# Idle value bank taken also directly behind its last use, down products of tiles 0 to 8 two steps later, weight turns moved off the changes of pairs

**Profile.** How to read it: one execution, slowest core, us unless ns; L and a number is a source line. 1 busy time by engine, 2 the same in 40 slices (tenths; PEclk the granted TensorE clock), 3 DMA queues, 4 the chain that set the end, 5 groups by cost and what they waited for, 6 DMA issues and landing times.

```text
span 1083.8 us, 21067 instructions
## 1 busy us (share of the span) xinstructions
PE 954.7 (88%) x7706; PEld 393.8 (36%) x7706; DVE 846.4 (78%) x1418; ACT 685.4 (63%) x1388; POOL 311.7 (29%) x335
## 2 busy tenths in 40 slices
PE   3588798999999999999989999999989998898575
PEld 2223233333333434343433333343434343343342
DVE  7777789898887888777777879687877888635886
ACT  2146567776776766767666767676666766766543
POOL 3011333333221413231322324141323233334232
PEclk9999999999999999999999999999999999999777
DMA  7971333232792221123932221216822020000001
GB/s 148 130 213 58 87 103 77 57 92 55 168 114 61 70 58 44 43 60 91 136 67 54 60 69 31 69 34 133 122 49 61 4 54 26 1 11 1 11 2 39
DMA packets 157231, 74.89 MB, mean 69 GB/s; under 512 B 111096, under 2 KB 142920, under 8 KB 157128
## 3 DMA queue, kind: packets, MB, share of 16 engines
q1 hardware_dynamic: 155240, 67.70, 29.4%
q0 software_dynamic: 1760, 5.77, 1.9%
q10 hardware_dynamic: 128, 0.07, 0.0%
HBM read 43.28 MB, written 4.19 MB: 44 GB/s over the span
## 4 chain that ended last, share of the span: by engine, by line
PE 44%; DVE 39%; issue 8%; ACT 5%; POOL 3%; DMA 0%; SPq 0%; DVEq 0%; ACTq 0%; POOLq 0%
DVE mch L1181 18%; PE ps L951 13%; PE ps L925 8%; PE ps L972 6%; PE ps L868 6%; PE ps L995 3%; DVE ff L1088 3%; PE ps L873 2%; DVE ff L1084 2%; ACT pr L686 1%; DVE upd L1224 1%; DVE hmax L1277 1%; DVE ff L1081 1%; POOL t_T L467 1%; DVE ff L1271 1%
## 5 line engine op out<-in xcount | busy, mean ns | idle before, releaser
L686 ACT ACTIVATE pr<-ps 128x512 f32<-128x512 f32 (+4 forms) x832 | 397.5, 531 | 186.1 <-PE ps L925 97.9
L1181 DVE TENSOR_REDUCE mch<-ps 128x2 f32<-128x1024 f32 (+4 forms) x416 | 431.7, 1055 | 46.2 <-PE ps L868 21.6
L951 PE MATMUL ps<-pr,vf 128*33 128x512 f32 (+4 forms) x1664 | 380.2, 537 | 0.0
L925 PE MATMUL ps<-qst,kst 97*64 97x512 f16 (+4 forms) x1600 | 251.0, 369 | 9.4 <-ACT pr L686 6.6
L868 PE MATMUL ps<-kTh,qTh 32*128 32x512 f16 (+4 forms) x832 | 155.1, 370 | 52.4 <-DVE mch L1181 36.7
L868 PEld LDWEIGHTS ps<-kTh,qTh 32*128 32x128 f16 x832 | 39.4, 91 | 263.2 <-DVE mch L1181 103.2
L925 PEld LDWEIGHTS ps<-qst,kst 97*64 97x64 f16 (+1 forms) x1600 | 77.4, 110 | 103.5 <-ACT pr L686 69.9
L951 PEld LDWEIGHTS ps<-pr,vf 128*33 128x33 f32 (+1 forms) x1664 | 86.0, 112 | 55.4 <-issue 2.3
L1263 DVE SCALAR_TENSOR_TENSOR ff<-ps,scs,wsb 128x352 f32<-128x352 f32 x56 | 32.4, 582 | 53.7 <-PE ps L972 53.7
L972 PE MATMUL ps<-wgu,t_T 128*64 128x352 bf16 x768 | 65.3, 312 | 0.0
L1172 DVE TENSOR_TENSOR kTl<-ps,kTh 128x1024 f16<-128x1024 f32 (+1 forms) x32 | 31.6, 992 | 42.9 <-ACT kTh L642 42.9
(11 more groups left out here) (156 smaller groups left out, 1194.0 us busy)
## 6 DMA issues: line engine op xcount, KB each, us to landing
kst<-kTh SPq DMA_DIRECT2D x128, 100.1 KB, 2.2
ksrc<-in_ctx SPq DMA_DIRECT2D x16, 768.0 KB
vf<-in_ctx SPq DMA_DIRECT2D x48, 256.0 KB, 5.6
kst<-kTl SPq DMA_DIRECT2D x64, 100.1 KB, 2.3
xs<-in_x SPq DMA_DIRECT2D x16, 256.0 KB, 4.1
qst<-qTh SPq DMA_DIRECT2D x128, 32.0 KB, 1.9
near<-in_ctx SPq DMA_DIRECT2D x4, 1024.0 KB, 7.7
out<-xs SPq DMA_DIRECT2D x16, 256.0 KB, 2.0
```

Source lines behind the costliest of these rows:

```text
L686: nc.scalar.activation(pr[0:kn, n % NP, q0:S], ps[0:kn, j, q0:S], ACT.Exp, scale=SCALE).then_inc(ex_done, 1)
L925: last = nc.tensor.matmul(ps[a:e, j, q0:S], kst[s][0:ST, r, k0 + a:k0 + e], qst[s][0:ST, r, q0:S], start=True, stop=(t < DT))
L951: nc.tensor.matmul(ps[64 * j:64 * j + VW, 2 + pp % 2, q0:S], vf[0:kn, t, h, :], pr[0:kn, n % NP, q0:S], start=(t == 0), stop=(t == NT - 1) ...
L1181: nc.vector.tensor_reduce(mch[:, qt, 2 * hp:2 * hp + 2, c], both[:, :, 0:k1 - k0], AX.X, ALU.max).then_inc(dve_free, 1)
```

**Starting point.**

| | us |
|---|---|
| median of 3 runs | 1081.37 (1081.37 to 1084.7) |
| profiled execution, its own time | 1085.51 |
| span of the profiled execution | 1083.8 |
| PE busy in the span | 954.7 (88%) |
| DVE busy | 846.4 (78%) |
| ACT busy | 685.4 (63%) |
| POOL busy | 311.7 (29%) |
| chain that ended last, by engine | PE 44%, DVE 39%, issue 8%, ACT 5%, POOL 3% |
| chain, largest lines | DVE maxima L1181 18%, PE values L951 13%, PE scores L925 8% |

**Reference program.**

```python
x = x + tanh(g_xattn) * mha(layernorm(x), ctx, ctx)      # 16 heads of 32, causal against the end of the context
x = x + tanh(g_ffn) * ffn(layernorm(x), ...)
# mha: scores q.k/sqrt(32), masked with -10000, softmax, times v
# ffn: rows quantized to fp8 with a scale for each row; w_gate, w_up, w_down likewise for each row of the weight
g = qlinear(qx, w_gate); u = qlinear(qx, w_up)           # 512 -> 1408
t = silu(g) * u                                          # quantized again, row by row
y = qlinear(qt, w_down)                                  # 1408 -> 512
```

**Modification.** The rule that the idle value bank rests a step between two jobs is dropped: a one-bank job takes it whenever it is idle, and then waits for the reader of the job before it in that bank. The down product of tiles 0 to 8, with its scaling on DVE and its adding on POOL, runs 27 steps behind the tile's begin, not 25. A weight turn (and the POOL subtraction one step ahead of it) that fell on the last step of a pair's values is moved two steps on, one that fell on the first step one step on.

```diff
-    TILE_STEPS, TILE_PERIOD = 27, 22
+    TILE_STEPS, TILE_PERIOD = 28, 22
...
+    def down_at(n):
+        return DOWN_AT + 2 if n < TAIL - 3 else DOWN_AT
...
     def weight_turn_at(j):
-        return weight_base(j) + (6 if j < DC else 4)
+        at = weight_base(j) + (6 if j < DC else 4)
+        return at + {NT - 1: 2, 0: 1}.get((at - LAG) % NT, 0) if j >= DC else at
...
-    spare, spare_at, before_values, slots = {}, {}, {}, []
+    spare, before_values, slots = {}, {}, []
...
         one = spare_bank(at) if at is not None and fits_one_bank(job) else None
-        if one is not None and at - spare_at.get(one, -9) >= 2:
+        if one is not None:
             banks[job], spare[job] = one, min((at - LAG) // NT, GALL * PAIRS - 1)
-            spare_at[one] = at
...
-            if k == DOWN_AT:
+            if k == down_at(n):
                 numbered("down", n, at=at)
...
-                    if k == DOWN_AT:
+                    if k == down_at(n):
                         add_hidden(pool, n)
...
-                    if k == DOWN_AT:
+                    if k == down_at(n):
                         down_turn(pe, n)
...
-                    if k == DOWN_AT:
+                    if k == down_at(n):
                         out_scaled(dve, s, n)
```

**Effect.** The kernel now needs 0.72% more time.

| | before | after |
|---|---|---|
| median, us | 1083.17 (11 runs) | 1091.89 (11 runs) |
| ratio, 95% interval | | 1.0072 [1.0057, 1.0086] |
| span of the profiled execution, us | 1083.8 | 1090.2 |
| PE / DVE / ACT busy, us | 954.7 / 846.4 / 685.4 | 955.9 / 845.0 / 684.8 |

A forecast was written before the change was run, and what follows sets the result against it. PE was taken to bound the kernel beside the attention (455.5 of 481 us busy). New waits of 15 us against 14 us won, with part waited for again, gave 3 to 4 us more: 1085 us, range 1073 to 1094.

The forecast's parts named there:

- 15 us of new waits: Whole kernel: 8 us behind nine down products plus 7 us behind seven weight turns, all in the idle bank.
- 14 us won: Whole kernel: some 10 us from the row turns leaving the rotation, about 4 us from fewer weight turns there.
- slower: Whole kernel: slower by over 0.3%, chance 0.39; faster by over 0.3% had 0.32, within 0.3% had 0.29.
- the discount: Whole kernel: DVE carries 39% of the chain, so part of PE's gain is waited for again; 3 to 4 us more.
- The wait behind a down product: Tiles: the pair's output turn waits in the idle bank for DVE's scaling, 0.9 us for each of nine tiles, 8 us.
- seven waits of 1 us: Weight turns: seven stand directly ahead of an output or suffix product in the same bank, 1 us each, 7 us.
- The estimate: Weight turns: the turn begun at 194.12 us would wait until ACT's copy ended at 195.07, so 1 us each.
- The gain of the rows: Tiles: the next maximum product needs the reduction before last; nine tiles at about 1.2 us each, some 10 us.
- The gain of having fewer weight turns in the rotation: Rotation of the slots: about 4 us won, an estimate, as DVE is the slower engine there.

**Why it became slower, and where the prediction held.**

The main cause: the change puts jobs into one PSUM bank directly one behind the other, and the second is the next instruction of PE, or follows a few products later, and then stands until another engine has read the first. PE stood 12.2 us in this way among the weights and 7.7 us behind eight down products; the waits that the change took away were 7.0 us and 17.0 - 8.7 = 8.3 us. With everything kept out of the bank directly behind a weight turn, the ratio to before fell from 1.0072 to 0.9990; with the down products at their later step, but in the rotation, to 1.0017. A smaller cause is the later step of the down products itself: with them at their old step the ratio was 0.9967.

**The direction was right, the size was not.** The prediction set 15 us of new waits against 14 us won, took off part of the gain as waited for again, and said 3 to 4 us slower; it was some 8 us (0.72%). It gave "slower" a chance of 0.39, not far above the others. That the forecast pointed the right way is in part luck: its waits alone came to 1 us, and the discount that made 3 to 4 us of it was wrong, as shown below.

**The wait behind a down product was right.** The prediction said that the pair's output turn stands 0.9 us behind the down product, until DVE has read it, for each of nine tiles. The trace shows 0.96 to 0.98 us eight times. At tile 8 it is worse: the rows of the next tile take the same bank in the same step, so three jobs stand in a row. The kernel after, timeline:

```profile
868.35 2.54 PE L998 MATMUL ps<-wdn,t_T 128*64 128x512 bf16 x22
...
871.85 0.33 PE L962 MATMUL ps<-idb,t_q 128*128 128x128 bf16 x3 [0.96 <-issue]
...
872.96 0.52 PE L909 MATMUL ps<-idf,oT 97*128 97x97 f32 x4 [0.72 <-issue]
```

PE stands twice, 0.96 and 0.72 us, and then runs at half clock (last section); that group lost 3.6 us. The prediction had one wait there.

**The weights were mis-sized: 7 us said, 12.2 measured.** The prediction counted seven waits of 1 us, of output turns and suffix products behind weight turns. Those seven came: five took 0.89 us, but the two behind the weights moved by two steps took 2.53 and 2.15 us, 9.1 us in all. Four others that it did not count, of a staged block, two turns of the maxima and a weight, took 3.0 us. The first of the two long ones, in order of time, kernel after:

```profile
165.62 0.44 PE L1010 MATMUL ps<-diag,onesf 128*128 128x128 f32 x2
166.09 0.40 ACT L618 ACTIVATE diag<-idf,wsc 128x128 f32<-128x128 f32 x1 [1.25 <-PE ps L1010]
166.40 1.06 ACT L689 ACTIVATE pr<-ps 128x512 f32<-128x512 f32 x2
167.36 0.49 ACT L654 ACTIVATE xlg<-xs,nmr,rstd 128x128 f32<-128x128 f32 x1
167.74 0.58 ACT L626 COPY wgu<-ps 128x512 bf16<-128x512 bf16 x1
168.21 0.28 ACT L628 COPY wsb<-ps 128x128 f32<-128x128 f32 x1
168.59 0.53 PE L909 MATMUL ps<-idf,oT 97*128 97x97 f32 x4 [2.53 <-issue]
```

ACT's scaling of the next weight (L618) is queued a step ahead of the moved turn but needs it done, so ACT idled 1.25 us; then exponentials and a normalized block ran first, and the copies that free the bank came last. The estimate took a place where the copy came soon after the turn. The Trainium skill, in "PSUM — Partial Sum Buffer", section "Engine vs sequencer instructions", says that the queues of ScalarE, VectorE and GpSimd are strictly first in, first out. The trace agrees: the copy starts 1.7 us after the turn's end (167.74 against 166.06), when ACT has done what stands ahead of it.

**The gain of the rows was right, and its discount wrong.** The prediction said that the turns of the quantized rows, moved from the rotation to the idle bank, give back about 10 us, of which part would be waited for again because DVE carries 39% of the chain. With these turns alone freed from the one-step rest in the kernel before, each group of 26 steps took 1.03 us less and the kernel 1.3% less, interval 0.8 to 1.8%: nothing was given back. DVE's 39% of the chain was no measure of how much would be: in that kernel it is 32%. The gain of having fewer weight turns in the rotation, 4 us said, was 7.0 us of waits. No row gave those 4 us, and the reason put beside them, that DVE is the slower engine there, is not borne out: from 60 to 325 us in the kernel before DVE was busy 220.0 us and PE 236.5, and 3.8 of the 7.0 us were waits for POOL.

**Not foreseen: the later step costs by itself.** With the down products later but in the rotation, a group of 26 steps took 57.45 us, against 57.01 at the old step. About 0.2 of these 0.44 us stand at the place that the down product left: its 2.54 us had covered ACT's exponentials behind a pair's short last key tile, and the scores that now follow there took 0.82 us, not 0.62. The rest is open. With the one-step rest of the bank put back and the later steps kept, the groups of the tiles took 1.19 us longer than before, although no turn waits behind a down product in its bank: PE's waits for DVE's reductions rose there instead. So the waits inside one bank are not the whole cost of the later step.

**The sum.** New waits of 12.2 + 7.7 + 1.7 = 21.6 us against 7.0 + 8.3 = 15.3 us won leave 6.3 us; the profiled spans differ by 6.4, the medians by 8.7. By the starts of the copy `mrow`, one for each group, 6.4 us were lost among the weights, 3.5 won in the eight groups behind them and 3.6 lost in that of tile 8; in the tiles the rows' gain and the down products' cost nearly cancel. The agreement of the sum is rougher than it looks: the 0.44 us of eight tiles (3.5 us) are not in it, and stretches at half clock fall differently in the two profiled executions.

**What to carry to other kernels.**

Before a buffer is used again without a pause, look at what the producer issues next: if that takes the same buffer, the producer stands for the whole of the reader's delay, its queue included, while a rotation through several buffers hides it. A rule such as "rest one step" should be lifted for each kind of job by itself; here the rows alone won 1.3%, and the same freedom for every kind, with the moves made to use it, lost 0.7%. When work is moved by a step or two, look for instructions of other engines that are queued ahead of it and wait for it, and for the waits that it covered at its old place.

**What the runs showed of the hardware.**

PE's clock fell to half behind the two waits of tile 8. Windows of the kernel after: length, busy us of each engine, granted clock, DMA share, GB/s:

```profile
872.00:874.00 2.00, 1.28 (x14) 0.69 (x14) 0.48 (x4) 0.59 (x1) 1.09 (x1) 1.00 0.02 7
874.00:875.00 1.00, 1.00 (x6) 0.28 (x4) 0.93 (x4) 0.82 (x2) 0.15 (x1) 0.52 0.66 248
875.00:876.00 1.00, 1.00 (x4) 0.00 (x0) 1.00 (x1) 0.27 (x1) 0.58 (x1) 0.50 0.00 0
876.00:877.00 1.00, 1.00 (x6) 0.29 (x6) 0.20 (x2) 0.00 (x0) 0.00 (x0) 0.50 0.00 0
877.00:878.00 1.00, 1.00 (x8) 0.35 (x6) 1.00 (x1) 0.60 (x2) 0.00 (x0) 0.78 0.00 0
```

From 872 to 874 us PE was busy 1.28 of 2 us at the full 2.4 GHz; from about 874 to 877.4 it ran at 1.2 GHz, and four value products took 1.92 us where 1.03 is usual. That costs about 1.7 us, as much as the two waits ahead of it. The two other kernels with these waits, the one with the stage of the weights as before and the one with nothing directly behind a weight turn, show the same fall (granted clock 0.76 from 868 to 872 us and 0.65 from 872 to 876); with the down products at their old step the granted clock was 1.00 from 840 to 900 us. The clock is no cause of the whole loss: between 60 and 1000 us the granted clock took 12.0 us from the profiled execution before and 10.3 us from the one after (one minus the clock, summed over windows of 4 us).
